# A three-layer graph network on one core: edge lists loaded straight from the inputs, a new order in layer 1, and smaller VectorE pieces

### What does this kernel compute?

```python
def edge_net(feat, efeat, W_e, b_e, bias, src, dst):          # layer 0
    ew = (efeat @ W_e + b_e).reshape(E, 16, 16)
    msg = jnp.einsum('ei,eio->eo', feat[src], ew)
    summed = jax.ops.segment_sum(msg, dst, num_segments=N)
    cnt = jax.ops.segment_sum(jnp.ones((E,)), dst, num_segments=N)
    return summed / jnp.maximum(cnt, 1.0)[:, None] + bias

def rgcn_layer(x, src, dst, edge_type, W, root, bias):        # layers 1 and 2
    out = x @ root + bias
    for r in range(8):
        mask = (edge_type == r).astype(x.dtype)
        s = jax.ops.segment_sum(x[src] * mask[:, None], dst, num_segments=N)
        cnt = jax.ops.segment_sum(mask, dst, num_segments=N)
        out = out + (s / jnp.clip(cnt, 1.0)[:, None]) @ W[r]
    return out

x = layernorm(x + edge_net(x, edge_attr, W_e, b_e, bias, src, dst))
h = relu(rgcn_layer(x, src, dst, edge_type, W1, root1, b1))   # 16 -> 32
h = rgcn_layer(h, src, dst, edge_type, W2, root2, b2)         # 32 -> 16
return layernorm(x + h)
```

### Which lines change?

Destinations, sources, types and the attributes of the first two chunks are loaded from the inputs themselves, ahead of the copies to DRAM (127 partitions full, the last one filled from a pad); the disorder flag compares neighbours in the tile loaded. What was loaded behind the flag is loaded ahead of it, and loaded again only in the sorting branch. Root weights and biases move from ScalarE's queue to SyncE's. In layer 1 the next chunk's norm, outer products and turns come ahead of this chunk's sums; its rows are copied slot by slot right behind the scans, and the last wide store of layers 0 and 1 has a semaphore of its own. Comparisons, scans, outer products and paddings on VectorE are cut into pieces of half the size. Three operations on the source slots move behind layer 0. The diff, cut to its core:

```diff
@@ -450,25 +456,58 @@
+        STORED_LAST = 32 * HALF - 16
+        ROWS_OUT = (1, GRP, 1)
...
+            def load_edges(to, of, pad, done):
+
+                sp.dma_start(to[0:FULL, :], of[0:FULL * T].rearrange("(p t) -> p t", p=FULL)).then_inc(done, 16)
+                sp.dma_start(to[FULL:P, 0:REST], of[FULL * T:E].rearrange("(p t) -> p t", p=1)).then_inc(done, 16)
+                sp.dma_start(to[FULL:P, REST:T], pad).then_inc(done, 16)
+
+            def load_first(to, of, k):
+
+                return sp.dma_start(to, bass.AP(of.tensor, of.offset + k * K * FEAT, [[T * FEAT, P], [FEAT, K], [1, FEAT]]))
+
+            sp.wait_ge(pool_made, 3)
+            load_edges(dst0_i, dst, pad_dst[:, 0:EP - E], dst0_in)
+            for ps, of in KEYS_BEFORE:
+                sp.dma_start(key_before[ps, :], dst[of.start * T:of.stop * T].rearrange("(p t) -> p t", t=T)) \
+                    .then_inc(dst0_in, 16)
+            load_edges(src_i, src, pad_i[:, :], src_in)
             sp.dma_start(d_dst[1:1 + E].rearrange("(a b) -> a b", a=80),
                          dst.rearrange("(a b) -> a b", a=80)).then_inc(dst_copied, 16)
             sp.dma_start(d_src[0:E].rearrange("(a b) -> a b", a=80),
                          src.rearrange("(a b) -> a b", a=80)).then_inc(src_copied, 16)
-            sp.wait_ge(pool_made, 4)
             sp.dma_start(d_dst[1 + E:EP + 2].rearrange("(a b) -> a b", a=1),
                          pad_dst[:, 0:EP - E + 1]).then_inc(dst_copied, 16)
             sp.dma_start(d_dst[0:1].rearrange("(a b) -> a b", a=1),
                          pad_dst[:, EP - E + 1:]).then_inc(dst_copied, 16)
             sp.dma_start(d_src[E:EP].rearrange("(a b) -> a b", a=1), pad_i[:, :]).then_inc(src_copied, 16)
...
+            sp.dma_start(cur_i[:, :], d_cur).then_inc(keys_in, 16)
+            sp.wait_ge(src_copied, 32)
+            sp.dma_start(src_rows[:, :].rearrange("u (g m) -> u g m", g=TURNS), d_src_u).then_inc(src_rows_in, 16)
+
+            def load_all(c):
+                j = c % 2
+                if c >= 2:
+                    sp.wait_ge(above_ready[j], c // 2)
+                sp.dma_start(src_all[j][:, :], d_src[c * K * P:(c + 1) * K * P]
+                             .rearrange("(a f) -> a f", a=1).to_broadcast([P, K * P])).then_inc(src_all_in[j], 16)
+
+            load_all(0)
+            load_all(1)
+            for to, of in ((prev_i, d_prev), (next_i, d_next)):
+                sp.dma_start(to[:, :], of).then_inc(edges_in, 16)
+            sp.wait_ge(pool_made, 4)
+            load_edges(typ_i, edge_type, pad_i[:, :], edges_in)
+            for j in range(2):
+                load_first(att[j][:, :, :], edge_attr, j).then_inc(L0["att_in"][j], 16)
...
@@ -499,24 +545,30 @@
                     sp.dma_start(cur_col[:, :], dst0_i[:, col]).then_inc(sort_col, 16)
                     sp.dma_start(got1[0][:, 0:1, 0:FEAT], x_src[:, col, :]).then_inc(sort_col, 16)
                 sp.wait_ge(sort_out, 64 * T)
-            sp.dma_start(src_i[:, :], d_src_t).then_inc(src_in, 16)
-            sp.dma_start(cur_i[:, :], d_cur).then_inc(keys_in, 16)
-            for ps, of in KEYS_BEFORE:
-                sp.dma_start(key_before[ps, :], d_cur[of, :]).then_inc(keys_in, 16)
-            sp.dma_start(src_rows[:, :].rearrange("u (g m) -> u g m", g=TURNS), d_src_u).then_inc(src_rows_in, 16)
-
...
+            sp.wait_ge(zeroed, 4)
+            for c, n, b in ((0, FEAT, bias0), (FEAT, HID, b1), (FEAT + HID, FEAT, b2)):
+                sp.dma_start(bias_row[:, c:c + n],
+                             b.rearrange("(a f) -> a f", a=1).to_broadcast([P, n])).then_inc(bias_in, 16)
+            for j in range(GRP):
...
             def store(layer, n, k):
                 j, f = k % 2, SLOTS[n]
                 of = rows[j][:, 0:K * f].rearrange("p (k f) -> p k f", k=K)
-                sp.wait_ge(layer["rows"], k + 1)
+                sp.wait_ge(layer["rows"], ROWS_OUT[n] * (k + 1))
                 if layer is not L2:
                     sp.dma_start(d_sum_t[n][:, chunk(k), :], of).then_inc(layer["stored"][j], 16)
-                sp.dma_start(d_grp_t[:, chunk(k), AT[n]:AT[n] + f], of).then_inc(layer["stored"][j], 16)
-
-            load0(0)
-            load0(1)
+                wide = sp.dma_start(d_grp_t[:, chunk(k), AT[n]:AT[n] + f], of)
+                if layer is not L2 and k == CHUNKS - 1:
+                    wide.then_inc(wide_last, 16)
+                else:
+                    wide.then_inc(layer["stored"][j], 16)
...
@@ -977,13 +1024,18 @@
             def sums_out(layer, n, k):
 
-                act.wait_ge(layer["scan"], k + 1)
                 if k >= 2:
                     act.wait_ge(layer["stored"][k % 2], (16 if layer is L2 else 32) * (k // 2))
-                size = SLOTS[n]
-                act.activation(rows[k % 2][:, 0:K * size].rearrange("p (c q) -> p c q", c=K),
-                               scanned[:, 0:size * (K + 1)].rearrange("p (q c) -> p c q", c=K + 1)[:, 1:, :],
-                               ACT.Copy).then_inc(layer["rows"], 1)
+                parts = GRP if layer is L1 or k == CHUNKS - 1 else 1
+                size = SLOTS[n] // parts
+                for part in range(parts):
+                    act.wait_ge(layer["scan"], GRP * k + GRP // parts * (part + 1))
+                    cols = slice(part * size, (part + 1) * size)
+                    ins = act.activation(rows[k % 2][:, 0:K * SLOTS[n]].rearrange("p (c q) -> p c q", c=K)[:, :, cols],
+                                         scanned[:, 0:SLOTS[n] * (K + 1)]
+                                         .rearrange("p (q c) -> p c q", c=K + 1)[:, 1:, cols], ACT.Copy)
+                    if layer is L1 or part == parts - 1:
+                        ins.then_inc(layer["rows"], 1)
 
...
@@ -1043,26 +1098,26 @@
 
             def layer1(j, i, ahead):
                 k = i * 2 + j
-                groups_go_on(L1, 1, j, i)
-                if k:
-                    sums_out(L1, 1, k - 1)
                 if ahead:
+                    groups_go_on(L1, 1, 1 - j, i + j)
                     x1_ahead(1 - j, i + j)
+                    x1_deviation(1 - j, i + j)
+                    x1_turned(1 - j, i + j)
                 act.wait_ge(L1["msg"], 4 * k + 4)
                 act.wait_ge(L1["grouped"], 2 * k + 1)
                 act.activation(u_src[:, chunk(k), :], ps_msg[j][:, 0:K * 2 * HID]
                                .rearrange("p (k f) -> p k f", k=K)[:, :, HID:], ACT.Copy).then_inc(L1["root_saved"], 1)
-                if ahead:
-                    x1_deviation(1 - j, i + j)
-
+                sums_out(L1, 1, k)
+
+            groups_go_on(L1, 1, 0, 0)
             x1_ahead(0, 0)
             x1_deviation(0, 0)
+            x1_turned(0, 0)
             for k in range(CHUNKS):
                 layer1(k % 2, k // 2, k < CHUNKS - 1)
...
@@ -1137,8 +1192,18 @@
             for w in (w0_in, w2_in, wr1, wr2):
                 dve.memset(w[:, :, :], 0.0).then_inc(zeroed, 1)
 
+            dve.memset(ones_t[:, :], 1.0).then_inc(consts_made, 1)
             dve.memset(key_before[0:1, :], 0).then_inc(key_made, 1)
-            dve.memset(ones_t[:, :], 1.0).then_inc(consts_made, 1)
+            dve.wait_ge(dst0_in, 80)
+            dve.tensor_tensor(fix[:, 1:T], dst0_i[:, 1:T], dst0_i[:, 0:T - 1], ALU.is_lt).then_inc(digits, 1)
+            dve.wait_ge(key_made, 1)
+            dve.tensor_tensor(fix[:, 0:1], dst0_i[:, 0:1], key_before[:, T - 1:T], ALU.is_lt).then_inc(digits, 1)
+            dve.wait_ge(digits, 2)
+            dve.tensor_reduce(small[:, 0:1], fix[:, :], AX.X, ALU.add).then_inc(digits, 1)
+            dve.wait_ge(digits, 3)
+            dve.wait_ge(disorder_sum, 1)
+            dve.tensor_copy(unsorted[:, :], ps_root[0:1, 0:1]).then_inc(flag_ready, 1)
+
             dve.memset(eps[:, :], EPS).then_inc(consts_made, 1)
             dve.memset(ones_h[:, :], 1.0).then_inc(consts_made, 1)
             dve.memset(tail[:, :], 0.0).then_inc(consts_made, 1)
...
                     dve.wait_ge(above_used[j], c // 2)
-                for a in range(0, K * P, K * P // 4):
-                    cols = slice(a, a + K * P // 4)
+                for a in range(0, K * P, K * P // 8):
+                    cols = slice(a, a + K * P // 8)
...
@@ -1406,16 +1459,21 @@
-                dve.wait_ge(layer["rows"], k)
                 dve.wait_ge(layer["mask"], k + 1)
                 dve.wait_ge(layer["grouped"], parts * (k + 1))
-                size = GROUP_F[n] if GROUP_F[n] < HID else HID // 2
-                for a in range(0, SLOTS[n], size):
-                    cols = slice(a * (K + 1), (a + size) * (K + 1))
-                    ins = dve.tensor_tensor_scan(scanned[:, cols],
-                                                 keep[k % 2][:, a:a + size, :].rearrange("p f c -> p (f c)"),
-                                                 group_part[:, cols], 0.0, ALU.mult, ALU.add)
-                ins.then_inc(layer["scan"], 1)
```

(153 more changed lines are left out.)

10 lines of the change are left out of this document (removed).

### Where does the old version spend its time?

One profiled execution on the slowest core, in us unless ns is written; L12 is line 12 of the kernel. 1 busy time (PEld: TensorE's weight loads), 2 busy tenths in 40 slices (PEclk: granted clock), 3 DMA queues, 4 the chain that ended last, 5 costly groups with the idle time before them and its releaser, 6 DMA issues.

```text
span 1991.9 us, 17493 instructions
## 1 busy us (share of the span) xinstructions
PE 1096.5 (55%) x4722; PEld 690.0 (35%) x4722; DVE 1340.2 (67%) x2448; ACT 874.3 (44%) x1821; POOL 1404.2 (70%) x1394
## 2 busy tenths in 40 slices
PE   3667878787615445445454236555545642365665
PEld 1323434333204445444444212222222210254554
DVE  5988999889735665656756435555455543589988
ACT  3637768676503444443443324444444430133233
POOL 4777777777647777777777177777777773777771
PEclk9979999898855555555555566677667665677777
DMA  7324646463412433434434312212212223445552
GB/s 208 87 66 106 149 109 147 108 149 94 88 24 44 118 103 96 118 100 98 118 88 111 114 22 41 40 32 41 40 31 41 40 34 63 125 131 149 147 139 72
DMA packets 227233, 180.67 MB, mean 91 GB/s; under 512 B 129772, under 2 KB 204882, under 8 KB 227034
## 3 DMA queue, kind: packets, MB, share of 16 engines
q1 hardware_dynamic: 176786, 139.46, 24.8%
q0 software_dynamic: 47664, 39.99, 12.4%
q10 hardware_dynamic: 2696, 0.23, 0.1%
HBM read 81.00 MB, written 102.37 MB: 92 GB/s over the span
## 4 chain that ended last, share of the span: by engine, by line
POOL 64%; issue 22%; DVE 5%; DMA 5%; PE 2%; ACT 1%; SPq 0%; POOLq 0%; DVEq 0%; ACTq 0%
POOL x_src L604 20%; POOL scratch L604 20%; POOL got L604 19%; POOL arena L686 6%; DMA arena<-group_sums,gidx 2%; DVE scanned L1415 1%; DMA group_sums<-rows 1%; ACT rows L984 1%; DVE x_src L1690 1%; PE ps_m L831 1%; DMA group_sums<-group_carry,carry_row 1%; PE ps_m L903 0%; DMA src_i<-edge_src 0%; DVE rel L1697 0%; PE ps_m L766 0%
## 5 line engine op out<-in xcount | busy, mean ns | idle before, releaser
L604 POOL DMA_INDIRECT x_src<-in_x,src_i x392 | 395.7, 1010 | 141.8 <-issue 123.6
L604 POOL DMA_INDIRECT got<-group_sums,last_of_src x392 | 400.2, 1021 | 126.0 <-issue 124.2
L604 POOL DMA_INDIRECT scratch<-group_sums,last_of_src x392 | 390.4, 996 | 124.7 <-issue 124.0
L766 PE MATMUL ps_m<-w,turned 128*128 128x512 f32 (+1 forms) x616 | 366.3, 707 | 83.1 <-DVE prod_both L1429 60.6
L956 ACT ACTIVATE sign_out<-ps_hist,arena 128x392 f16<-128x392 f32 x392 | 226.9, 583 | 107.3 <-PE ps_hist L718 95.8
L1415 DVE TENSOR_TENSOR_SCAN scanned<-keep,group_part 128x240 f32<-128x240 bf16 (+1 forms) x448 | 259.3, 646 | 18.8 <-ACT rows L984 10.5
L686 POOL DMA_INDIRECT arena<-group_sums,gidx x200 | 210.1, 1051 | 63.2 <-issue 56.1
L821 PE MATMUL ps_turn<-ident,prod_both 128*128 128x128 f32 x224 | 60.9, 428 | 298.5 <-DVE prod_both L1580 298.5
L984 ACT ACTIVATE rows<-scanned 128x952 f32<-128x952 f32 (+2 forms) x84 | 190.7, 2270 | 38.7 <-DVE scanned L1415 38.7
L1429 DVE TENSOR_TENSOR prod_both<-ps_m,rel 128x512 f32<-128x512 f32 x112 | 70.0, 625 | 186.7 <-PE ps_m L766 185.7
L1436 DVE TENSOR_REDUCE part_sum<-prod_both 128x64 f32<-128x1024 f32 (+1 forms) x224 | 184.3, 844 | 0.0
(11 more groups left out here) (221 smaller groups left out, 2109.3 us busy)
## 6 DMA issues: line engine op xcount, KB each, us to landing
group_sums<-rows SPq DMA_DIRECT2D x56, 896.0 KB
group_sums<-rows SPq DMA_DIRECT2D x56, 476.0 KB
arena<-edge_src SPq DMA_DIRECT2D x28, 896.0 KB, 7.0
group_sums<-rows SPq DMA_DIRECT2D x28, 448.0 KB
x_src<-in_x,src_i POOLq DMA_INDIRECT x392
got<-group_sums,last_of_src POOLq DMA_INDIRECT x392
scratch<-group_sums,last_of_src POOLq DMA_INDIRECT x392
x_src<-in_x SPq DMA_DIRECT2D x20, 280.0 KB
```

The lines of the kernel that those rows point to most:

```text
L604: pool.indirect_dma_start(out=to[:, t, :], out_offset=None, in_=table, in_offset=bass.IndirectOffsetOnAxis(ap=of[:, k * K + t:k * K + t + ...
L766: mm = pe.matmul(ps_msg[g % 2][:, cols * t:cols * (t + at_once)], turns[:, g * P:(g + 1) * P], w[:, t:t + at_once, :], start=True, stop=True)
```

### What were the times without the change?

| What | us |
|---|---|
| median of 3 runs (1993.55 to 2000.26) | 1997.39 |
| the profiled execution, and its span | 1993.69, 1991.9 |
| GpSimd busy (70% of the span) | 1404.2 |
| VectorE busy (67%) | 1340.2 |
| TensorE matmuls busy (55%) | 1096.5 |
| VectorE busy from 45 to 300 us, and from 300 to 540 us | 228.07, 212.99 |
| gathers of layers 0, 1, 2 (392 each): busy | 395.7, 400.2, 390.4 |
| the same: mean of one, in ns | 1010, 1021, 996 |
| the chain that ended last: GpSimd's work in it | 64% |

### What did the forecast say?

The prediction took GpSimd's indirect gathers, what must land before them and what remains behind the last one as the bound. Its sum: 1997 - 12 - 11 - 4 - 10 + 4 = 1964 us, 8 times in 10 between 1932 and 1988 us.

### Did it help?

Change in run time: -1.5%.

The kernel takes 1968.22 us after the change (median of 4 runs, 1965.58 to 1971.69), against 1998.64 us before in the same comparison: ratio 0.9853, 95% interval 0.9828 to 0.9878. The forecast was 1964 us, between 1932 and 1988 us. The profiled execution has a span of 1969.9 us, 22.0 us less than that of before; it is the slowest of its four runs (1971.69 us) and that of before one of the fastest (1993.69 us), so the stretches read from the two traces add up to 22.0 us and not to the 30.4 us between the medians.

The account below looks back on a forecast made before the run.

Parts of the forecast that it names:

- half pieces: Gathers of three layers, stretched by waits about 75 us: halved VectorE pieces may give back a seventh, minus 10 us.
- Layer 1's end: Behind layer 1's last gathers: new chunk order about 7 us, slot-wise row copies 2, no wide-store wait some 2; minus 11 us.
- The start: Before layer 0's first gather: loads straight from inputs, first in queue, bring it to about 8 us; minus 12 us.
- Layer 0's price for smaller pieces: Layer 0 on VectorE: 224 more instructions cost 13 to 36 us, most hidden in idle time; plus 4 us.
- its strongest way to a slower kernel: VectorE paces layer 0, 722 added instructions lengthen all layers by 44 us: 2014 us; chance of any slower result 0.07.
- The last stores and row copies of layers 0 and 2: Ends of layers 0 and 2: layer 0's last store and both layers' last row copies, minus 4 us.

### Why the time came near, and where the sum was wrong

The kernel became 1.5% faster, near the 1964 us forecast, but through other terms than the sum had: the gathers gave more than forecast, the start lost where it was to win, and layer 0 lost more than it was to lose.

**The main cause is the halved scans of layers 1 and 2.** GpSimd issues the gathers that pace both layers: in the kernel before, VectorE waited for gathered rows in nearly every one of the 28 chunks (us, times; layer 1, then layer 2).

```profile
  DVE found L1541: 189.1, 28
```

```profile
  DVE padded L1648: 64.0, 27
```

The median gather takes 944 ns; those that ran while VectorE scanned 240 columns took longer. One chunk of layer 1 in the timeline of the kernel before, and one after the change:

```profile
1024.72 0.94 POOL L604 DMA_INDIRECT got<-group_sums,last_of_src  x1 [0.30 <-issue]
...
1025.30 4.50 DVE L1415 TENSOR_TENSOR_SCAN scanned<-keep,group_part 128x240 f32<-128x240 bf16 x8 [0.49 <-ACT rows L984]
...
1025.96 1.30 POOL L604 DMA_INDIRECT got<-group_sums,last_of_src  x1 [0.30 <-issue]
1027.57 1.34 POOL L604 DMA_INDIRECT got<-group_sums,last_of_src  x1 [0.30 <-issue]
1029.21 1.34 POOL L604 DMA_INDIRECT got<-group_sums,last_of_src  x1 [0.30 <-issue]
```

```profile
1032.16 4.99 DVE L1473 TENSOR_TENSOR_SCAN scanned<-keep,group_part 128x120 f32<-128x120 bf16 x16
...
1032.90 1.02 POOL L658 DMA_INDIRECT got<-group_sums,last_of_src  x1 [0.30 <-issue]
...
1034.22 0.94 POOL L658 DMA_INDIRECT got<-group_sums,last_of_src  x1 [0.30 <-issue]
...
1035.46 0.94 POOL L658 DMA_INDIRECT got<-group_sums,last_of_src  x1 [0.30 <-issue]
```

Three gathers beside eight scans lose some 0.4 us each; beside sixteen scans of half the length, in nearly the same total time, they lose almost nothing here. Over the whole of layer 1, the gathers that ran beside scans and no other instruction of VectorE took 1222 ns on the mean before (57 of them) and 1007 ns after (101); with 240 columns put back in layers 1 and 2 and all else as changed it was 1237 ns (70), and the kernel took 1992.82 us, 24.6 us more. The forecast gave half pieces 10 us over three layers and called that its least certain term; the mechanism was right, the size was off: the streams of layers 1 and 2 became 10.2 and 14.2 us shorter. The Trainium skill, "SBUF — State Buffer", section "SBUF: two separate sides", says that VectorE and GpSimd share one pair of ports under an exclusive lock, which an instruction holds from start to end, and counts a VectorE instruction with two inputs in SBUF among those that take it, against a GpSimd operation that reads SBUF. The traces agree: beside scans, whose two inputs lie in SBUF, no gather of layer 1 lost more than one scan takes (the longest took 1346 ns before, 402 ns above the median, and a scan 633 ns), though no run shows the lock itself. Layer 1's longest gathers ran not beside scans but beside its outer products, whose two inputs lie in SBUF as well: 1382 ns before, at products of 512 columns, and 1190 ns after, at 256. What the halving of these products gave no run took alone.

**Layer 1's end was right in size, its split was not.** The forecast took 11 us off: 7 for passing the last chunk through TensorE while the chunk ahead of it is summed, 2 for rows copied slot by slot, 2 for not waiting on the wide store. From the test of the last gathered rows to layer 2's first gather it was 43.1 us before and 31.3 us after. Taken from the last gather itself it was 45.6 and 35.8 us, 9.8 us won, as the last gather's rows were tested 2.0 us later behind its start than before (4.5 us in place of 2.5). With the old order alone put back the stretch from the test was 42.8 us and the kernel took 1980.41 us, 12.2 us more. So slot-wise rows and the separate wait are worth 0.3 us without the order; what they add within it was not tried alone.

**The start went wrong: "I expect the first gather at about 8 us, and VectorE's preparation moves up with it: minus 12 us."** The first gather came at 22.0 us (20.4 us before), and VectorE's first product in layer 0 at 68.6 us (59.1 us before). The step took it that a load issued first lands first and fast. But the direct loads cover 127 partitions, and while they ran the transfer engines were busy to 0.07 on the mean, one of 16, at 24 GB/s; destinations, sources and, later, types (VectorE waited 7.5 us for these) each took that path. With the loads cut into 112 and 15 partitions the first gather started at 10.3 us, VectorE's first product at 49.0 us, each 10.1 us ahead of the kernel before where 12 us were forecast, and the kernel took 1946.52 us, 21.7 us less than the change as made. So the path that the step counted on was there; what it had wrong was the time that such a load takes. The Trainium skill, "DMA: Bandwidth & Descriptors", section "Why a DMA increments its semaphore by 16 and not by 1", says that a transfer from this kind of queue spreads over the largest number of engines, up to 16, that divides its slowest dimension, and names 127 partitions as a case of one engine; the 0.07 agrees.

**Layer 0's price for smaller pieces was mis-sized.** The forecast put plus 4 us, since VectorE's idle time would hide most of 13 to 36 us. It named the failure of this step itself, as its strongest way to a slower kernel: VectorE, 89% busy in layer 0, would set the pace there in place of the gathers. In layer 0 that came about. VectorE waited 13.7 us for gathered rows there before and 0.2 us after. The late start alone is not the reason: with the loads cut into 112 and 15 partitions VectorE's first product came 38.7 us behind the first gather, as in the kernel before, and with the halves kept it waited for no gathered row of layer 0 at all. With layer 0's comparisons and scans whole again and the late start kept it waited 2.6 us, and the kernel took 1956.67 us: the halves cost 11.6 us there, where 4 us were forecast. A shorter hold paid where the gathers paced the layer, and cost where VectorE did.

**The last stores and row copies of layers 0 and 2 came as forecast (minus 4 us).** From the last scan's end to layer 1's first gather it was 12.2 us before (558.8 to 571.0) and 8.9 us after (572.5 to 581.4); from layer 2's last gather to the first of the last stage it was 29.6 and 29.0 us. No run undid these parts alone.

So the sum came out near by luck: its errors cancelled for the most part. Up to layer 1's first gather the forecast had 12 us won at the start, 4 lost to pieces and some 3 won with the last store, 11 us in all; the traces show 10.4 us lost there, 21 us to the worse. The gather streams of layers 1 and 2 were to win 10 us at most and won 24.4 us, 14 us to the better. The sum promised 33 us; the two traces differ by 22.0 us, the medians by 30.4 us.

### What carries over to other kernels?

Cut the vector instructions that run beside gathers issued by GpSimd into short pieces where the gathers set the pace, and leave them long where VectorE does; count which of the two waits for the other, layer by layer. Before a load is moved to the front, look at how many partitions it has: here one of 127 rows went at 24 GB/s, and with the loads cut into 112 and 15 rows over 100 GB/s moved. A correct total is no proof of its terms; only the runs that undid one part each showed that a faster kernel lay beside this one. The cut loads and layer 0's whole pieces were not run together.

### What was not expected of the hardware?

- One odd partition count cost 21.7 us of the whole kernel: a 194.5 KB load of 127 partitions kept one transfer engine in 16 busy, and the issue of the next small transfer on the same queue took 7.23 us for the source ids and 9.03 us for the types. With the loads cut into 112 and 15 partitions the same issues took 0.25 and 0.36 us.
- GpSimd's gathers are lengthened by some of VectorE's instructions with both inputs in SBUF: in layer 1 by up to 0.40 us beside scans of 240 columns and 0.44 us beside outer products of 512, by up to 0.20 and 0.25 us at half these sizes (1346, 1382, 1142 and 1190 ns against 944). Of the gathers that ran beside the products of layers 0 and 2, which read one input from PSUM, and beside nothing else on VectorE, none took longer than 954 ns before or after (197 gathers).
- Halving layer 0's 112 comparisons of 448 columns raised VectorE's busy time for them from 44.7 to 61.4 us; one takes 461 ns on the mean whole and 344 ns halved.
